# Key-value, attention, depthwise and projection products on 32-bit values in place of pairs of 16-bit halves

**Profiler page.** How to read it: one execution, slowest core, us unless ns; L and a number is a source line. 1 busy time by engine, 2 the same in 40 slices (tenths; PEclk the granted TensorE clock), 3 DMA queues, 4 the chain that set the end, 5 groups by cost and what they waited for, 6 DMA issues and landing times. The chain is left out here.

```text
span 3109.4 us, 58175 instructions
## 1 busy us (share of the span) xinstructions
PE 2402.4 (77%) x22608; PEld 1598.4 (51%) x22608; DVE 1953.7 (63%) x3336; ACT 1438.4 (46%) x2472; POOL 299.6 (10%) x188
## 2 busy tenths in 40 slices
PE   0039999999999999957676776765665899999998
PEld 0036666666666666623343343334655566666665
DVE  8955556565656556468888888881111466666666
ACT  2234334252433334136565565550111677777775
POOL 2312212131312212100000000000000000000000
PEclk9979999999999999978888888887887999999999
DMA  9976666666666666333433334429998544544553
GB/s 393 419 282 213 228 213 241 222 230 237 225 225 230 236 216 237 122 125 125 141 129 128 133 129 131 138 92 276 347 353 281 190 167 168 190 173 170 181 183 109
DMA packets 310201, 639.44 MB, mean 206 GB/s; under 512 B 14736, under 2 KB 195472, under 8 KB 308880
## 3 DMA queue, kind: packets, MB, share of 16 engines
q1 hardware_dynamic: 293968, 560.29, 53.2%
q0 software_dynamic: 16064, 76.55, 6.3%
HBM read 459.15 MB, written 177.64 MB: 205 GB/s over the span
## 5 line engine op out<-in xcount | busy, mean ns | idle before, releaser
L605 PE MATMUL pc<-xh,wdh 128*128 128x392 f16 x1536 | 512.4, 334 | 48.2 <-DVE wdl L507 33.3
L507 DVE SCALAR_TENSOR_TENSOR wdl<-pm,wdh 128x512 f16<-128x512 f32 x384 | 264.7, 690 | 402.0 <-ACT wdh L453 394.6
L605 PE MATMUL pc<-xh,wdl 128*128 128x392 f16 x1536 | 511.9, 333 | 0.8 <-issue 0.8
L605 PE MATMUL pc<-xl,wdh 128*128 128x392 f16 x1536 | 512.1, 333 | 0.0
L453 ACT ACTIVATE wdh<-pm 128x512 f16<-128x512 f32 x384 | 227.3, 594 | 564.1 <-PE pm L592 564.1
L654 PE MATMUL pk<-wh,hh 128*128 128x512 f16 x448 | 200.0, 446 | 232.9 <-DVE kv L857 221.1
L592 PEld LDWEIGHTS pm<-bg,wr 128*128 128x128 f16 x9216 | 332.9, 100 | 87.2 <-DMA wr<-wpair 23.0
L592 PE MATMUL pm<-bg,wr 128*128 128x64 f16 x9216 | 346.0, 196 | 30.0 <-DMA wr<-wpair 29.8
L1105 PE MATMUL pq<-dq,tz 128*128 128x224 f16 x1536 | 183.3, 286 | 103.2 <-issue 80.2
L520 DVE SCALAR_TENSOR_TENSOR xg<-pc,xg 128x392 f32<-128x392 f32 x384 | 203.8, 559 | 77.2 <-PE pc L605 77.2
L1105 PEld LDWEIGHTS pq<-dq,tz 128*128 128x128 f16 x1536 | 157.2, 103 | 129.3 <-issue 82.0
(11 more groups left out here) (163 smaller groups left out, 4726.7 us busy)
## 6 DMA issues: line engine op xcount, KB each, us to landing
wr<-wpair SPq DMA_DIRECT2D x384, 512.0 KB, 4.3
vd<-dt SPq DMA_DIRECT2D x32, 1024.0 KB, 4.4
tz<-gd SPq DMA_DIRECT2D x16, 2048.0 KB, 22.3
dq<-vd SPq DMA_DIRECT2D x8, 4096.0 KB, 23.7
od<-ot SPq DMA_DIRECT2D x8, 3584.0 KB, 21.4
hq<-hd SPq DMA_DIRECT2D x32, 896.0 KB, 5.7
wt<-od SPq DMA_DIRECT2D x32, 896.0 KB, 4.7
xs<-in_x SPq DMA_DIRECT2D x32, 784.0 KB, 23.1
```

The lines of the kernel that those rows point to most:

```text
L507: dve.scalar_tensor_tensor(wdl[:, H, :, u, :], pm[u % 4][:, :].rearrange("p (b m) -> p b m", b=GS), 1.0 / GSC, wdh[:, H, :, u, :], ALU.mul ...
L605: last = pe.matmul(pc[k][:, 0:NT], wk[:, H, i, u, :], xk[:, i, c, k, dy:dy + IMG, :], start=(c == dy == 0 and wk is wdh and xk is xh), sto ...
```

**Old kernel.**

- device time, median of 3: 3112.29 us (3110.16 to 3114.24)
- profiled execution, its own time: 3111.14 us
- its span: 3109.4 us
- TensorE busy: 2402.4 us (77%)
- VectorE busy: 1953.7 us (63%)
- ScalarE busy: 1438.4 us (46%)
- one 32-bit weight load of the spread (sf, line 1472), mean of 256: 190 ns
- bytes moved: 639.44 MB, mean 206 GB/s
- GB/s of the slices from 2099 to 2410 us, mostly the depthwise stage: 276, 347, 353, 281

**Reference program.**

```python
def feature_map(t):
    t = relu(t) + 1e-5
    t = t * t
    return t / maximum(sqrt(sum(t * t, axis=1, keepdims=True)), 1e-12)

h = group_norm(x)
q, k, v = split(einsum('bchw,oc->bohw', h, qkv_w) + qkv_b)     # 256 channels each, 784 pixels
q, k = feature_map(q), feature_map(k)
z = einsum('bd,bdn->bn', mean(k, axis=2), q) + 1e-5
vkT = einsum('bin,bjn->bij', v * scale, k * scale)             # 256 x 256 for each image
attn = einsum('bij,bjn->bin', vkT, q) / z
attn = attn / sqrt(mean(attn * attn, axis=1) + 1e-5) * norm_w
dw = depthwise_conv_5x5(v, dwc_w) + dwc_b
out = x + einsum('bdhw,cd->bchw', attn + dw, proj_w) + proj_b
```

**Change tried.** Where the kernel made three products of halves it now makes one product of 32-bit operands: in the key-value product, in the depthwise convolution, in the product of the stored matrix with the queries and in the projection. The projections to queries, keys and values keep their halves. The instructions that split the operands are gone, with their buffers and semaphores. Keys are scaled in place; the values with the column of ones behind them are read where VectorE put them; values and taps go through memory once in 32 bits instead of twice in 16. The projection's weights are loaded once more in 32 bits. The factor of the stored matrix moves into the eviction of its product.

```diff
-            vd = nc.dram_tensor("vd", (QC, P, B, 2 * QW * BLK), F16).ap()
+            vd = nc.dram_tensor("vd", (QC, P, B, QW * BLK), F32).ap()
...
-            gd = nc.dram_tensor("gd", (C, 2, GT), F16).ap()
+            gd = nc.dram_tensor("gd", (C, GT), F32).ap()
...
-        kv = sb("kv", [P, 2, NB, 2 * C])
+        kv = sb("kv", [P, 2, NB, 2 * C + 2])
...
-        kh = sb("kh", [P, 2, NB, C], F16)
-        kl = sb("kl", [P, 2, NB, C], F16)
-        vh = sb("vh", [P, 2, NB, C + 2], F16)
-        vl = sb("vl", [P, 2, NB, C + 2], F16)
-        dt = sb("dt", [P, 2, QC, 2, QW, BLK], F16)
+        dt = sb("dt", [P, 2, QC, QW, BLK])
...
-            def keys_high(s, par, g):
+            def keys_scaled(s, par, g):
                 act.wait_ge(kr_ok, 2 * s + g + 1)
                 for j in range(*PARTS[g]):
-                    last = act.activation(kh[:, par, j], kv[:, par, j, 0:C], ACT.Copy, scale=kr[:, par, j:j + 1])
-                last.then_inc(kh_ok, 1)
-
-            def values_high(s, par):
-                if not (isinstance(s, int) and s < 2):
-                    act.wait_ge(v_full[CC - 1], s - 1)
-                    act.wait_ge(dt_ok, s - 1)
-                full(act, k_free, KV(s, NB - 1))
-                act.activation(vh[:, par, :, 0:C], kv[:, par, :, C:2 * C], ACT.Copy).then_inc(vh_ok, 1)
...
                     keys_norm(s, par, 0)
-                    values_high(s, par)
                     keys_norm(s, par, 1)
-                    keys_high(s, par, 0)
+                    keys_scaled(s, par, 0)
...
-            def keys_low(s, par, g):
-                dve.wait_ge(kh_ok, 2 * s + g + 1)
-                for j in range(*PARTS[g]):
-                    last = dve.scalar_tensor_tensor(kl[:, par, j], kv[:, par, j, 0:C], kr[:, par, j:j + 1], kh[:, par, j],
-                                                    ALU.mult, ALU.subtract)
-                if g:
-                    last.then_inc(kl_ok, 1)
...
-            def values_low(s, par):
-                dve.wait_ge(vh_ok, s + 1)
-                dve.tensor_tensor(vl[:, par, :, 0:C], kv[:, par, :, C:2 * C], vh[:, par, :, 0:C], ALU.subtract).then_inc(vl_ok, 1)
...
-                dve.wait_ge(vl_ok, s + 1)
-                for a, t in enumerate((vh, vl)):
-                    for px, blocks, cols in ((slice(0, P), slice(1, NB), slice(1, NB)),
-                                             (slice(0, P // 2), slice(0, 1), slice(NB, NB + 1)),
-                                             (slice(P // 2, P), slice(0, 1), slice(0, 1))):
-                        last = dve.tensor_copy(dt[px, par, :, a, :, cols],
-                                               t[px, par, blocks, 0:C].rearrange("p j (q c) -> p q c j", c=QW))
+                for px, blocks, cols in ((slice(0, P), slice(1, NB), slice(1, NB)),
+                                         (slice(0, P // 2), slice(0, 1), slice(NB, NB + 1)),
+                                         (slice(P // 2, P), slice(0, 1), slice(0, 1))):
+                    last = dve.tensor_copy(dt[px, par, :, :, cols],
+                                           kv[px, par, blocks, C:2 * C].rearrange("p j (q c) -> p q c j", c=QW))
                 last.then_inc(dt_ok, 1)
...
             def product(s, par):
-                pe.wait_ge(kl_ok, s + 1)
-                pe.wait_ge(vl_ok, s + 1)
+                pe.wait_ge(kx_ok, 2 * s + 2)
                 for c in range(CC):
                     need(pe, v_free[c], s)
-                    ch = slice(P * c, P * c + P)
-                    products(pe, pv[c][:, 0:C + 1], [t for j in range(NB) for t in pairs(
-                        kh[:, par, j, ch], kl[:, par, j, ch], vh[:, par, j, 0:C + 1], vl[:, par, j, 0:C + 1])], v_full[c])
+                    products(pe, pv[c][:, 0:C + 1], [(kv[:, par, j, P * c:P * c + P], kv[:, par, j, C:2 * C + 1])
+                                                     for j in range(NB)], v_full[c])
 
             pe.wait_ge(dv, 2)
...
-        tz = sb("tz", [P, TB, TC, 2, 2 * P], F16)
-        dq = sb("dq", [P, 2, B, 2, QW, BLK], F16)
+        tz = sb("tz", [P, TB, TC, 2 * P])
+        dq = sb("dq", [P, 2, B, QW, BLK])
...
                     for b in range(2):
-                        high, low = [tz[:, u % TB, ch % TC, a, P * b:P * b + P] for a in range(2)]
-                        terms += pairs(high, low, dq[:, q % 2, :, 0, ch % QW, b:b + NB], dq[:, q % 2, :, 1, ch % QW, b:b + NB])
-                    for i, (w, m) in enumerate(terms):
-                        last = pe.matmul(bank[:, k * B * NB:(k + 1) * B * NB], w, m, start=(i == 0 and k == 0),
-                                         stop=(i == len(terms) - 1), skip_group_check=True)
+                        last = pe.matmul(bank[:, k * B * NB:(k + 1) * B * NB], tz[:, u % TB, ch % TC, P * b:P * b + P],
+                                         dq[:, q % 2, :, ch % QW, b:b + NB], start=(b == 0 and k == 0),
+                                         stop=(b == 1), skip_group_check=True)
                 last.then_inc(d_full, 1)
 
...
-                    sp.wait_ge(tl_ok, 2 * s - 2)
+                    sp.wait_ge(asq_ok, 2 * s - 2)
...
-            def queries_high(s, h):
-                act.wait_ge(tf_ok, 2 * s + h + 1)
-                act.activation(both(th, h), both(tf, h), ACT.Copy).then_inc(th_ok, 1)
...
-            def product_high(s, par, half):
+            def key_mean(s, par, half):
                 act.wait_ge(vk_in[par], 16 * (half + 1))
-                for c in range(CC):
-                    act.activation(vkh[:, c], vk[:, par, c, 0:C], ACT.Copy, scale=1.0 / (KS * N)).then_inc(vkh_ok, 1)
                 for c in range(CC):
                     last = act.activation(kmb[:, c], mean_px, ACT.Copy, scale=vk[:, par, c, C:C + 1])
...
                         continue
                     job = A(s, AT + n)
                     full(act, a_full, job)
-                    act.activation(pixels(af[:, par], m, h), pa[job[0]][:, 0:HP[h + 1] - HP[h]], ACT.Copy).then_inc(a_free[job[0]], 1)
...
-            def y_high(r, rp, h):
-                act.wait_ge(d_free, 4 * r + 2 * h + 2)
-                act.activation(both(yh, h), both(af[:, rp], h), ACT.Copy).then_inc(yh_ok, 1)
...
-            def product_low(s, par):
-                for c in range(CC):
-                    dve.wait_ge(vkh_ok, CC * s + c + 1)
-                    last = dve.scalar_tensor_tensor(vkl[:, c], vk[:, par, c, 0:C], 1.0 / (KS * N), vkh[:, c],
-                                                    ALU.mult, ALU.subtract)
-                last.then_inc(vkl_ok, 1)
-
-            def query_low(s, h):
-                dve.wait_ge(th_ok, 2 * s + h + 1)
-                dve.tensor_tensor(both(tl, h), both(tf, h), both(th, h), ALU.subtract).then_inc(tl_ok, 1)
...
-            def y_low(r, rp, h):
-                dve.wait_ge(yh_ok, 2 * r + h + 1)
-                dve.tensor_tensor(both(yl, h), both(af[:, rp], h), both(yh, h), ALU.subtract).then_inc(yl_ok, 1)
...
                     part = pixels(xr[:, rp], m, h)
-                    dve.scalar_tensor_tensor(part, pb[job[0]][:, 0:HP[h + 1] - HP[h]], 1.0 / WS, part,
-                                             ALU.mult, ALU.add).then_inc(b_free[job[0]], 1)
+                    dve.tensor_tensor(part, pb[job[0]][:, 0:HP[h + 1] - HP[h]], part, ALU.add).then_inc(b_free[job[0]], 1)
...
-            def attended(s, m, h):
+            def attended(s, par, m, h):
                 n = CC * h + m
                 job = A(s, AT + n)
                 free(pe, a_free, job)
                 ch = slice(P * m, P * m + P)
-                products(pe, pa[job[0]][:, 0:HP[h + 1] - HP[h]], [t for c in range(CC) for t in pairs(
-                    vkh[:, c, ch], vkl[:, c, ch], pixels(th, c, h), pixels(tl, c, h))], a_full[job[0]])
+                products(pe, pa[job[0]][:, 0:HP[h + 1] - HP[h]], [(vk[:, par, c, ch], pixels(tf, c, h)) for c in range(CC)],
+                         a_full[job[0]])
 
...
                 for n, (m, hm) in enumerate(parts):
                     if hm != h:
                         continue
                     job = BJ(r, 2 + n)
                     free(pe, b_free, job)
-                    wc = slice(3 * C + P * m, 3 * C + P * m + P)
-                    products(pe, pb[job[0]][:, 0:HP[h + 1] - HP[h]], [t for c in range(CC) for t in pairs(
-                        wh[:, c, wc], wl[:, c, wc], pixels(yh, c, h), pixels(yl, c, h))], b_full[job[0]])
+                    products(pe, pb[job[0]][:, 0:HP[h + 1] - HP[h]], [(wp[:, c, P * m:P * m + P], pixels(af[:, rp], c, h))
+                                                                      for c in range(CC)], b_full[job[0]])
 
             def slot(s, par, half, kind):
                 live, before = kind != "rest", kind != "first"
...
                 if live:
-                    pe.wait_ge(vkl_ok, s + 1)
-                    pe.wait_ge(tl_ok, 2 * s + 1)
-                    attended(s, 0, 0)
```

(1 more changed line is left out.)

**After the run.** The kernel now needs 8.3% less time.

The changed kernel takes 2853.28 us (median of 4 runs, 2850.9 to 2856.41) against 3111.22 us for the kernel before (median of 4 runs): a ratio of 0.9172, 95% interval 0.9156 to 0.9188.

The account below looks back on a forecast made before the run. The prediction took VectorE, then TensorE, to bound the key-value stage, transfers the depthwise stage and TensorE most of attention. Its terms summed as 3112 - 190 - 10 + 65 = about 2980 us, range 2920 to 3045.

Parts of the forecast that it names:

- VectorE's work that is no longer needed: Key-value stage: VectorE loses low halves and one of two sets of copies, some 8 us of its 20 an image.
- sum of TensorE's matmuls: Key-value stage: 6.5 us of direct products plus 9.0 us for keys and values, 15.5 us an image.
- this allowance: Key-value stage: 17 us an image taken where TensorE needs 15.5, giving 190 us less.
- The forecast's condition: Key-value stage: TensorE needs 15.5 us an image if it keeps its full clock once its gaps close.
- the old pace: Key-value stage before the change: an image takes about 23 us, by 1644 matmuls, 84 an image.
- 65 us more in all: Attention: direct products cost 3 us more an image, shorter waits save about 1 us; 2 x 32 taken as 65 us more.
- 10 us less from longer runs of taps: Depthwise stage: bound by transfers at 350 GB/s, same bytes; longer runs may help a little, 10 us less.
- the price of a 32-bit product: TensorE: about 1.8 ns a column for 32-bit products against 0.42 ns in 16 bits.
- The feared case: 32-bit weight loads not hidden under matmuls add 0.38 us to each of 46 direct products an image: about 3430 us; slower 0.04.
- rounding the sum up: Whole kernel: 3112 - 190 - 10 + 65 given as about 2980 us.

**Why the forecast had the direction right and the size wrong.**

**The main cause of the gain is VectorE's work that is no longer needed in the key-value stage, and the forecast named it.** That stage fell from 749.9 to 492.5 us, 257 of the 258 us of the net gain. Two runs show whose work it was. With VectorE's low halves and second copies left out of the old kernel, and all its 16-bit products kept, the kernel took 2872.7 us: 238 us gone without one direct product. With the same VectorE work put back into the changed kernel, for nothing, it took 3053.7 us: 200 us lost again. Direct products are no cheaper on TensorE, 6.07 us an image where the 42 of halves take 4.6 at the full clock (0.11 us each); they need no low halves, and making and copying those set the pace. TensorE's lower clock in the old stage, 0.84, was not what held it: of the 450 us from 1560 to 2010 us VectorE was busy 390 and waited 46.7 for ScalarE's halves, and for TensorE 0.2 us, at its evictions:

```profile
L857 DVE SCALAR_TENSOR_TENSOR kv<-pk,bkb 128x512 f32<-128x512 f32 x133 | 86.6, 682 | 1.2 <-PE pk L654 0.2
```

**Wrong: the pace that TensorE sets once VectorE is free.** The forecast's sum of TensorE's matmuls said 15.5 us an image, and it then took 17, with no row for the difference: this allowance is the step that failed. The stage takes 492.5 / 32 = 15.4 us an image, and in the steady part 15.13 us, TensorE's own work and no gap. The waits for which 17 left room are not there: TensorE runs four blocks ahead of VectorE's evictions, each product waits one image behind its keys, and VectorE, now with 3.7 us to spare an image (59 of 240 us idle), is always in time. The timeline of the old kernel shows one wait in full, with the matmuls of 512 columns around it:

```profile
1796.92 0.38 PE L654 MATMUL pk<-wh,hl 128*128 128x512 f16 x1
1804.87 0.61 PE L654 MATMUL pk<-wh,hh 128*128 128x512 f16 x1 [7.57 <-DVE kv L857]
1805.28 0.63 PE L654 MATMUL pk<-wl,hh 128*128 128x512 f16 x1
...
1808.69 0.51 PE L654 MATMUL pk<-wh,hh 128*128 128x512 f16 x1
1809.03 0.38 PE L654 MATMUL pk<-wl,hh 128*128 128x512 f16 x1
```

TensorE stood for 7.57 us, and the matmuls after it started 0.43 us apart instead of 0.216, until 1809 us: the granted clock from 1804.87 to 1808.69 us was 0.50, 1.2 GHz in place of 2.4. The forecast's condition, that the clock comes back once the gaps close, held: 1.00 in the changed kernel, 0.84 before. The allowance cost (17 - 15.4) x 32 = 51 us of the error, the old pace taken as 23 us where 749.9 / 32 gives 23.4 another 13, and 6 x 32 = 192 taken as 190 another 2.

**Wrong in size: attention.** The forecast took 3 us an image more for the direct products and 1 us less for waits, so 65 us more in all. The stage grew by 18 us; with attention alone put back to halves the kernel took 2833.5 us, 20 less than with the whole change. By the timelines of one image the attended and projected products take 10.7 us (forecast 11.3) where the halves took 8.8 and not about 8: six matmuls of 448 columns on fp32r halves take 1.3 to 1.4 us and not 1.1. So the products cost 1.9 us more. The waits and gaps gave back about 1.3 us, by difference. (The busy times with attention put back and with the whole change give 1.5 and 0.9 us an image for the same two terms.) TensorE's waits from 2440 to 2800 us in the old kernel and in the changed one (us in total, times, longest):

```profile
PE pz L1440 <- ACT tf L1241: 14.0, 18, 0.8
PE pd L1459 <- DVE af L1355: 13.2, 17, 0.8
```
```profile
PE pz L1350 <- ACT tf L1191: 13.5, 17, 0.8
```

The wait of the transposes for VectorE, 0.78 us an image, is gone, since VectorE no longer makes low halves between its steps; with attention put back to halves it is there again, 13.1 us in the same stretch. The rest of the 1.3 us are gaps of up to 0.3 us between groups of matmuls. The wait for the feature map stays, as no conversion lay on it. Together the difference is 0.57 us an image, 21.09 to 21.66 us between the same matmuls of two images, or 18 us over 32.

**Right: the depthwise stage.** Forecast 10 us less from longer runs of taps at the same bytes; measured 16.5. With the taps read in 512-byte runs again, in two transfers for each one, and the products left direct, the stretch went from 247 to 268 us. The kernel before took 264 us at that run length. The Trainium skill, page "DMA: Bandwidth & Descriptors", section "Why small descriptors are slow (HBM only)", says that every packet carries a fixed overhead; the traces agree in direction, with 277,698 packets in the whole kernel and 349 GB/s in the stage against 310,722 packets and 322 GB/s.

**Right: the price of a 32-bit product.** The forecast took 1.8 ns a column from a matmul of 224 columns; with 257 columns it is 1.69 ns, four times the 0.42 ns of f16. The Trainium skill, page "FP8 and Floating Point Precision", section "TensorE Precision Notes", says that true FP32 goes through the array in four passes; the trace agrees with its ratio of 4.0. The feared case, weight loads of 0.19 us that add to each record, did not come: a record of 257 columns starts every 0.217 us with its load of 0.189 us hidden.

Together these give the error of 127 us: about 67 in the key-value stage, 47 in attention, 6 in the depthwise stage, 3 from rounding the sum up, and 4 from the work before the key-value stage. Those 4 are no effect of the change that the runs can show: in three kernels that are alike up to there the stage began at 1356, 1358 and 1361 us, against 1362 in the old kernel.

**What to carry to other kernels.**

Before weighing what a data type costs on TensorE, ask which engine prepares its operands: here direct products that take 6.07 us an image on TensorE in place of 4.6 won 257 us in the stage where VectorE's conversions set the pace, and direct products lost 18 to 20 us in the stage where TensorE did. Decide it stage by stage: direct products in the first two stages and halves in the third gave 2833.5 us, better than either everywhere. And when a sum of TensorE's work says 15.5 us and the buffers let it run ahead, add no allowance that no row shows.

**What the runs showed of the hardware that was not expected.**

A 128 x 128 weight load of a 32-bit operand takes 0.189 us against 0.098 in f16, and yet hides fully under 257 columns (0.217 us a record). On the 224 columns of the depthwise stage, where a record is shorter, loads and matmuls are busy almost alike, 206.0 and 211.6 us of 247; what shorter matmuls would cost wasn't tried. Two transfers of 1 MB in place of one of 2 MB, with runs of 512 bytes, took 11.7 us each to land against 19.2 for the one with runs of 1024 bytes. And VectorE's copies of 64 x 256 values took 0.73 us in f16 before and 0.39 us in 32 bits after, while those of 128 x 1536 took 1.75 to 1.79 and 1.72 us: the narrower type did not copy faster here. Why was not tried.
